# The order of the twenty products of a unit: mask products for all row blocks first, then the products with g

**Profile.** The page is one execution under the profiler, slowest core; times in us unless marked ns, Lnnn a source line. Parts: engine busy times, 40 slices in busy tenths (PEclk is TensorE's granted clock), DMA queues, the critical chain, the costliest instruction groups (busy, mean ns, idle before and its releaser), DMA issues.

```text
span 715.5 us, 18755 instructions
## 1 busy us (share of the span) xinstructions
PE 678.9 (95%) x5568; PEld 675.5 (94%) x5568; DVE 482.5 (67%) x855; ACT 400.2 (56%) x702; POOL 225.4 (32%) x347
## 2 busy tenths in 40 slices
PE   4996959999999999999999999999999999999994
PEld 3996959999999999999999999999999999999994
DVE  5994625558765786559755876578655975587654
ACT  4885625546655655565555665566556555565543
POOL 3431112223432234223422343223422342234321
PEclk9998889999999999999999999999999999999998
DMA  6231453333343334332443334333433244333420
GB/s 198 76 122 24 15 106 117 111 109 117 118 151 128 117 104 160 130 111 96 141 151 105 116 117 152 127 117 109 154 129 119 89 147 146 107 114 118 160 75 29
DMA packets 37004, 82.87 MB, mean 116 GB/s; under 512 B 6912, under 2 KB 19328, under 8 KB 36992
## 3 DMA queue, kind: packets, MB, share of 16 engines
q1 hardware_dynamic: 36848, 82.21, 34.8%
q10 hardware_dynamic: 144, 0.53, 0.2%
HBM read 78.52 MB, written 4.21 MB: 116 GB/s over the span
## 4 chain that ended last, share of the span: by engine, by line
PE 90%; DMA 4%; issue 2%; DVE 1%; ACT 1%; POOL 1%; SPq 0%; ACTq 0%; POOLq 0%; DVEq 0%
PE acc L694 34%; PE acc L698 17%; PE acc L696 17%; PE acc L699 17%; PE pf L677 5%; DMA raw<-in_adjt 2%; DMA sl_scratch<-lr 1%; DMA a_bc<-in_a_sa 1%; PE pt L665 1%; ACT stage L385 0%; ACT stage L458 0%; DVE wprod L565 0%; POOL rstd L283 0%; POOL mask L273 0%; ACT xn L343 0%
## 5 line engine op out<-in xcount | busy, mean ns | idle before, releaser
L499 DVE SCALAR_TENSOR_TENSOR e<-e,cap,mask 128x512 f32<-128x512 f32 x256 | 200.0, 781 | 200.4 <-POOL mask L273 155.5
L273 POOL TENSOR_SCALAR mask<-raw 128x512 fp32r<-128x512 f32 x256 | 177.9, 696 | 438.6 <-PE acc L699 422.9
L371 ACT ACTIVATE g_hi<-e 128x512 fp32r<-128x512 f32 x256 | 161.6, 631 | 255.9 <-DVE e L499 245.0
L694 PE MATMUL acc<-feat_hi,mask 128*128 (+1 forms) x1024 | 291.7, 285 | 10.0 <-DVE g_lo L504 10.0
L698 PE MATMUL acc<-feat_lo,g_hi 128*128 (+1 forms) x1024 | 290.8, 284 | 0.0
L696 PE MATMUL acc<-feat_hi,g_hi 128*128 (+1 forms) x1024 | 290.3, 283 | 0.0
L694 PE MATMUL acc<-feat_lo,mask 128*128 (+1 forms) x1024 | 289.9, 283 | 0.0
L699 PE MATMUL acc<-feat_hi,g_lo 128*128 (+1 forms) x1024 | 289.3, 283 | 0.0
L694 PEld LDWEIGHTS acc<-feat_hi,mask 128*128 128x128 f32 x1024 | 195.0, 190 | 11.9 <-issue 11.6
L504 DVE TENSOR_TENSOR g_lo<-e,g_hi 128x512 fp32r<-128x512 f32 x256 | 197.8, 773 | 0.1
L694 PEld LDWEIGHTS acc<-feat_lo,mask 128*128 128x128 f32 x1024 | 195.2, 191 | 0.0
(11 more groups left out here) (55 smaller groups left out, 263.4 us busy)
## 6 DMA issues: line engine op xcount, KB each, us to landing
raw<-in_adjt SPq DMA_DIRECT2D x128, 512.0 KB, 3.2
xin<-in_x SPq DMA_DIRECT2D x16, 256.0 KB, 2.7
xres<-in_x SPq DMA_DIRECT2D x8, 512.0 KB, 3.4
out<-xres SPq DMA_DIRECT2D x7, 512.0 KB, 3.0
lbc<-sl_scratch SPq DMA_DIRECT2D x8, 256.0 KB, 3.5
wraw<-in_weights ACTq DMA_DIRECT2D x1, 520.0 KB, 3.8
out<-xres SPq DMA_DIRECT2D x4, 128.0 KB, 1.8
a_bc<-in_a_sa SPq DMA_DIRECT2D x1, 256.0 KB, 5.7
```

The source lines that it names most:

```text
L273: pool.tensor_scalar(mask[:, s, :], raw[:, s, :], 1.0, 0.0, ALU.mult, ALU.add).then_inc(mask_done, 1)
L371: act.activation(g_hi[:, s, :], e[:, s, :], ACT.Copy).then_inc(ghi_done, 1)
L499: dve.scalar_tensor_tensor(out=e[:, s, :], in0=e[:, s, :], scalar=cap[:, bass.ds(j, 1)], in1=mask[:, s, :].bitcast(F32), op0=ALU.min, op1= ...
L694: mm = pe.matmul(acc[:, ib, 1, 0:MC], mask[:, s, cols], feat(f, 1, 2, 2 + MC), start=(first and i == 0), stop=(last and i == 1))
```

**Timings so far.**

| | before |
|---|---|
| time, median of 3 runs | 717.53 us (716.92 to 718.49) |
| profiled execution, span | 715.5 us |
| TensorE products (PE) | 678.9 us busy, 95% |
| VectorE (DVE) | 482.5 us busy, 67% |
| ScalarE (ACT) | 400.2 us busy, 56% |
| GpSimd (POOL) | 225.4 us busy, 32% |
| wait of the mask product (L694) for `g_lo` (L504) | 10.0 us in 8 waits, the longest 8.5 us |

**Task.**

```python
h = jnp.maximum(_layernorm(x, axis=-1), 0.0)

type_sum_a = adj_a @ x
type_sum_b = adj_b @ x
attn_a = jax.nn.sigmoid(jnp.concatenate([type_sum_a, x], axis=1) @ Wa.T + ba)
attn_b = jax.nn.sigmoid(jnp.concatenate([type_sum_b, x], axis=1) @ Wb.T + bb)
h = x @ W_sa
s_left = h @ a_sa[0, :Hd]
s_right = h @ a_sa[0, Hd:]
scores = s_left[:, None] + s_right[None, :]
e = jnp.where(adj_a != 0, jnp.exp(-jax.nn.leaky_relu(scores, 0.01)), 0.0)
attn = e / (jnp.sum(e, axis=1, keepdims=True) + 1e-05)
x_a = attn @ h
x_b = adj_b @ (x @ W_gcnb) + b_gcnb
return jax.nn.sigmoid(attn_a * x_a + attn_b * x_b)

x = x + _L0_gnn_ref(h, adj, adj, ...)
```

**Change tried.** In a unit the four row blocks are gone through twice: first the two mask products of each, then, after the wait for `g_lo`, the three g products of each. The number of products and of waits is the same. The waits for free banks in the first unit of a group stay ahead of the mask products.

```diff
                 n = g * NB + j
                 first = free is not None
                 pe.wait_ge(mask_done, n + 1)
-                pe.wait_ge(glo_done, n + 1)
 
                 def feat(f, t, c0, c1):
                     return f[:, bass.ds(j, 1), t, c0:c1].rearrange("p b n -> p (b n)")
...
                     if first:
                         free(ib)
                     for i, f in enumerate((feat_hi, feat_lo)):
-                        mm = pe.matmul(acc[:, ib, 1, 0:MC], mask[:, s, cols], feat(f, 1, 2, 2 + MC),
-                                       start=(first and i == 0), stop=(last and i == 1))
+                        pe.matmul(acc[:, ib, 1, 0:MC], mask[:, s, cols], feat(f, 1, 2, 2 + MC),
+                                  start=(first and i == 0), stop=(last and i == 1))
+                pe.wait_ge(glo_done, n + 1)
+                for ib in range(GB):
+                    cols = slice(ib * P, (ib + 1) * P)
                     pe.matmul(acc[:, ib, 0, 0:MC], g_hi[:, s, cols], feat(feat_hi, 0, 0, MC), start=first, stop=False)
 
                     pe.matmul(acc[:, ib, 0, 2:MC], g_hi[:, s, cols], feat(feat_lo, 0, 2, MC), start=False, stop=False)
```

**Predicted.** The prediction took TensorE to set the time, busy 95% of the span. Boundary stalls of 7.4 us plus 0.7 for later last evictions minus 1.7 in the first group gave 6.4 us slower: 723.9 us, range 720.4 to 726.5.

**After the run.** The edit hardly moved the run time (-0.16%).

The changed kernel takes 717.07 us (median of 20 runs, 715.82 to 718.02); the kernel before, beside it, 718.19 us (20 runs, 716.92 to 719.09). The ratio is 0.9984, with a 95% interval from 0.9977 to 0.9991: about 1.15 us faster. The forecast was 723.9 us, slower.

What follows compares the result with a forecast made beforehand.

Steps and rivals of the forecast that it cites:

- in the steady groups no wait on VectorE shows: Units of the steady groups: TensorE is busy 95% of the span, so moving the g_lo wait gains almost nothing.
- The prediction's own rival: Unit starts: hidden g_lo gaps are real, some 1.2 us a group won, boundary stalls only 0.6, about 713 us; faster 0.06.
- the first unit of a group will stall: Group boundary: the next group's first unit needs all four blocks within eight products, before the serial ScalarE evictions free them.
- this costs 1.05 us at each boundary: Group boundaries: a new TensorE stall of about 1.05 us in pieces at each of seven, 7.4 us in all.
- four evictions of 0.60 us need 2.40 us: Group's last unit: evictions, serial on ScalarE from 162.82, done at 163.42, 164.02, 164.62 and 165.22.
- 0.23 us for the wait and the weight load: Group boundary: last eviction done at 165.22, release 0.15 us later plus weight load, fourth block's product at about 165.45.
- the last evictions end 0.7 us later: Kernel end: the last evictions, ending at 706.50 before, end 0.7 us later, and the final arithmetic follows them.
- 1.7 us are won in the first group: First group, once: TensorE stands until 102.05, mask ready at 99.67; eight mask products of 0.215 us fit, about 1.7 us gained.

**Why the prediction was wrong.**

The forecast was 723.9 us, 6.4 us slower. The measured change is 1.15 us in the other direction, 717.07 against 718.19 us (ratio 0.9984, 0.9977 to 0.9991).

A unit is the 20 products for one block of 128 neighbours; 32 units, counted from 0, make a group of 512 output rows, and there are 8 groups.

**The main cause of the outcome** is a gain inside the groups that the sum had at zero. In the old order the first product of every unit waits for `g_lo`. Once in each of the seven groups behind the first that tile is very late: VectorE's subtraction took 2.49 us instead of 0.68, held by GpSimd's 2.23 us addition for the finished group, and the start of unit 14 came 0.39 us late (unit 13 took 2.78 us against 2.39 after the change). Smaller delays stood in unit 14 itself and at unit 3. With the mask products ahead of the wait all of these vanish. With the new order in the 30 inner units of a group and the old order in its first and last, a group took 76.73 us against 77.43, and the kernel was 0.93% faster (ratio 0.9907). In the full change this gain of about 0.7 us a group meets a loss of 0.65 us a group at the boundary, where the forecast had 1.05. They cancel (77.40 against 77.43 us). What remains is 0.46 us more at the end, and a gain that comes once, in the first group, of about 1.4 us by subtraction.

Point by point:

- That in the steady groups no wait on VectorE shows, so that moving the wait for `g_lo` gains almost nothing there: this step failed, and it had the largest share in the error, 4.8 of 7.5 us. By itself it would have left the forecast at 1.6 us slower; the sign turned with the mis-sized boundary beside it. The kernel before lists that wait with 10.0 us in 8 waits, the longest 8.5 us; the other seven, 1.5 us in all, are one per group, exactly the late `g_lo`. The listing shows only part of it: it has 0.22 us for a hole that is 0.38 us by product starts. The prediction's own rival held this time, as 77.4 us a group against 76.2 for its products; it put it at 1.2 us a group, where 0.70 was there to win, since without the delays a product takes 76.73 / 640 = 0.120 us and not 0.119. With the addition on GpSimd cut from 2.23 to 0.47 us, which leaves most of the residual out of the output of those seven groups, the old order gained 0.48% (ratio 0.9952), 0.49 us a group; with the same cut the new order gained nothing (0.9987 against 0.9984). So 0.49 of the 0.70 us is that one wait. Another 0.1 is at unit 3, and the last 0.1 is spread over many units; the cause of these two is not shown.
- That the first unit of a group will stall, as the fourth row block is wanted after six products and freed by the last of four serial evictions: right in mechanism. With the new order in the first and last units alone the kernel was 0.63% slower (ratio 1.0063), about 4.5 us.
- That this costs 1.05 us at each boundary: mis-sized, it is 0.65, and 4.6 instead of 7.4 us in all. The step taken was that four evictions of 0.60 us need 2.40 us. Before the change they started 0.60 us apart because TensorE finished a row block every five products, 5 x 0.12 us. Free to run, the four take 2.08 us, so they start (2.08 - 0.60) / 3 = 0.49 us apart, and the last ends at 165.33 and not 165.65 us, counted from the measured start of the first at 163.25. The Trainium skill, "ScalarE: Activation LUTs", section "What ACT_TABLE_LOAD costs", says that ACTIVATEs issued back to back overlap by about 93 ns. The trace is near that, with 0.60 - 0.49 = 0.11 us. TensorE's product for the fourth block also started 0.05 us after the last eviction ended (165.38 and 165.33), where the prediction had 0.23 us for the wait and the weight load.
- That the last evictions end 0.7 us later: 0.46 us, for the same reason (0.92 us behind the last product before, 1.38 after).
- That 1.7 us are won in the first group, where the mask of the waiting unit is ready at 99.67: wrong in its reading, and near in size by luck. The mask at 99 us belongs to the next unit, unit 8; that of the waiting unit 7 was ready at 87.80, and its mask products ran before the wait, at 93.52. VectorE makes g of the next unit ahead of `g_lo` of this one, and that ties this unit to the next unit's load. From the end of `g_lo` to the start of unit 8 it took 4.2 us before and 2.9 after, but in the traces this did not last: unit 8 then took 3.71 us instead of 2.42, because the granted clock was still at 0.50, the 1.2 GHz level, from 106 to 108 us, where before it was at 1.00. Up to the start of unit 9 it is 6.6 us in both. By medians the gain is there: with the new order in the first group alone the kernel was 1.9 us faster than the same program with the old order. The traces of that pair show 0.2 us of it behind the wait, so where it arises stays open.

The corrected sum: boundaries 7 x 0.65 = +4.6, inside the groups -7 x 0.68 = -4.8, last evictions +0.5; together +0.3 us. The measured -1.15 leaves about -1.4 us to the first group, which is taken from the medians and not from a trace. The profiled executions alone differ by +0.6 us. In the trace after, TensorE resumed in the first group 0.46 us later (102.51 against 102.05), for a load that landed later, and the low clock lasted until 108.2 us against 105.2. Of the 20 runs of the changed kernel four have a mean granted clock of 0.987 and take 715.8 to 716.0 us, the other 16 have 0.982 or 0.983 and take 716.0 to 718.0; the profiled one is of the latter. Two single executions are therefore no measure of this change; the medians of 20 each are.

**What to carry to other kernels.**

A consumer that waits for its last input ahead of work that does not need it turns every late input into a hole; look for such holes in the starts of a period's units, and not only in the list of waits: here it had 1.5 us for seven of them, and a group had 0.70 us to win. But where an order also fixes when outputs are finished and when they are needed again, keep the old order at the edges: the new order in the inner units alone was 0.93% faster where the whole change gave 0.16%. Operations whose spacing equals the pace of their producer say nothing of their own rate. And a gain behind a long wait has to be read some units on: here 1.3 us up to the next unit was nothing one unit later, as the low clock lasted longer.

**What the runs showed of the hardware.**

- A subtraction of VectorE with both inputs in SBUF (0.68 us alone) took 2.49 us when an addition of GpSimd with both inputs in SBUF (2.23 us) had started 0.29 us ahead of it, and ended 0.55 us after that addition. With the addition at 0.47 us it took 0.73 us and ended 0.54 us after it. The Trainium skill, "SBUF — State Buffer", section "Who interferes with whom", says that a VectorE instruction with two SBUF inputs contends with a GpSimd instruction that reads SBUF; its section "Summary: rules for kernel authors" adds that the second one to issue is blocked until the first finishes. The traces agree in order and nearly in size: 0.55 and 0.54 us were left after the addition, where the whole subtraction takes 0.68.
- Four evictions of 128 x 516 from PSUM by ScalarE, 0.60 us each, take 2.08 us when nothing holds them, 0.49 us from start to start.
- Behind the long wait in the first group TensorE ran at the 1.2 GHz level (a product every 0.21 us) for 2.7 to 3.6 us in the four executions with the old order there, and for 3.6 to 5.7 us in the four with the new order, in which eight products stood ahead of the wait. No run shows what decides that length.
- A stall that comes in pieces of 0.1 us between products is listed with about 60% of its length (2.7 of 4.6 us).
